# New order of work in two stage fronts, and the unread products taken out, in an eight-core six-layer kernel

## The edit

All five calls of `unread_products` go. In attention, the values' bias is no longer added to the values: ScalarE makes the high part of the values from PSUM, VectorE the low part, and GpSimd adds the bias to the residual rows X, which VectorE waits for ahead of the loop of the tiles. The low parts of the turned rows of groups 2 and 3 go from VectorE to GpSimd. The scores of tile 0 with the keys of group 0 are taken ahead of group 3's projections, and VectorE's maxima ahead of the last low parts of values and queries. In the first top-2 mixture, `up(0, 0..3)` and `up(1, 0)` stand between the turns and the logits; ScalarE's relu and high parts, and VectorE's low parts of step 0, come into the front too; the low parts of the turned rows of groups 2 and 3 go to GpSimd, and the coefficients' turn comes after `down(0)`.

```diff
 # attention, VectorE
-                for g in range(GROUPS):
+                for g in range(3):
                     fr.vector_next(dve, chain, g + 2)
-                    if g + 1 < GROUPS:
-                        low(g + 1, (g + 1) % 2)
-                    project(g, g % 2)
-                for c in range(NC):
+                    if g == 0:
+                        low(1, 1)
+                    low_values(g, g % 2)      # vl = psum - vh
+                    low_keys(g, g % 2)
+                    low_queries(g, g % 2)
+                chunk_max(0, 0)
+                low_keys(3, 1)
+                for c in range(1, NC):
                     chunk_max(0, c)
+                low_values(3, 1)
+                low_queries(3, 1)
+                dve.wait_ge(biased, GROUPS)
 # attention, GpSimd
+                for g in (2, 3):
+                    pool.wait_ge(high_ready, g + 1)
+                    pool.wait_ge(xT_ready, g + 1)
+                    pool.wait_ge(q_ready, g - 1)
+                    nc.gpsimd.tensor_tensor(xl[:, g % 2, :], xT[:, g % 2, :], xh[:, g % 2, :].bitcast(F32), ALU.subtract)\
+                        .then_inc(late_ready, 1)
+                pool.wait_ge(fr.xn_ready, GROUPS)
                 for g in range(GROUPS):
-                    pool.wait_ge(v_done, g + 1)
-                    nc.gpsimd.tensor_copy(vh[:, rows, :], v[:, g % 2]).then_inc(vh_ready, 1)
...
+                    rows = X[:, g * GT:(g + 1) * GT, :]
+                    nc.gpsimd.tensor_tensor(rows, rows, W.bvb[:].unsqueeze(1).to_broadcast([P, GT, D]), ALU.add)\
+                        .then_inc(biased, 1)
 # attention, ScalarE, project(g)
+                    act.wait_ge(v_ready, g + 1)
+                    nc.scalar.activation(vh[:, g * GT:(g + 1) * GT, :]..., psum[:, VB[par], :], ACT.Copy)\
+                        .then_inc(vh_ready, 1)
 # attention, TensorE
-                unread_products(nc, psum, 7, W, 14)
...
+                    if g == 2:
+                        pe.wait_ge(kl_ready, 1)
+                        pe.wait_ge(ql_ready, 1)
+                        pe.wait_ge(high_ready, 3)
+                        scores(0, 0)
-                for done in (kl_ready, ql_ready, v_done):
+                pe.wait_ge(high_ready, GROUPS)
+                for c in range(1, NC):
+                    pe.wait_ge(kl_ready, c + 1)
+                    scores(0, c)
+                for done in (ql_ready, v_done):
                     pe.wait_ge(done, GROUPS)
-                for c in range(NC):
-                    scores(0, c)
 # first top-2 mixture, TensorE
-                    unread_products(nc, psum, 7, W, 12)
-                ro.tensor_front(pe)
-                for c in range(FC):
-                    up(0, c)
+                    ro.tensor_transpose(pe, 0)
+                    ro.tensor_transpose(pe, 1)
+                    ro.tensor_logits(pe, 0)
+                    pe.wait_ge(ro.low_ready, 1)
+                    up(0, 0)
+                    up(0, 1)
+                    ro.tensor_logits(pe, 1)
+                    ro.tensor_transpose(pe, 2)
+                    up(0, 2)
+                    pe.wait_ge(ro.low_ready, 2)
+                    ro.tensor_transpose(pe, 3)
+                    up(0, 3)
+                    ro.tensor_logits(pe, 2)
+                    pe.wait_ge(hf_ready, 1)
+                    up(1, 0)
+                    ro.tensor_logits(pe, 3)
...
+                    if n == 1 and splits is None:
+                        ro.tensor_coef(pe)
+                        pe.wait_ge(ro.late_ready, 1)
 # first top-2 mixture, VectorE
+                    ro.vector_next(dve, chain, 3)
+                    ro.vector_logits(dve, 1)
+                    low(0, 0)
+                    low(0, 1)
+                    ro.vector_logits(dve, 2)
+                    low(0, 2)
+                    ro.vector_logits(dve, 3)
+                    low(0, 3)
+                    dve.wait_ge(ro.logits_used, G)
                 ro.vector_best(chain)
                 ro.vector_second(dve, chain)
-                for c in range(FC):
-                    low(0, c)
```

More of the change, by code:

```diff
@@ L145, in vector_next, with gpsimd_power, gpsimd_root @@
             self.vector_normalize(dve, g)
+    def gpsimd_power(self, pool):
+        self.nc.gpsimd.memset(self.power[:], -0.5).then_inc(self.power_ready, 1)
+        pool.wait_ge(self.power_ready, 1)
+    def gpsimd_root(self, pool, g):
+        nc, part = self.nc, self.group_tiles(g)
+        if not self.known:
+            pool.wait_ge(self.var_ready, g + 1)
+        nc.gpsimd.tensor_scalar(self.veps[:, part], self.mv[:, part, 1], LN_EPS, None, ALU.add)\
+            .then_inc(self.veps_ready, 1)
+        pool.wait_ge(self.veps_ready, g + 1)
+        nc.gpsimd.tensor_tensor(self.rstd[:, part], self.veps[:, part], self.power[:, part], ALU.pow)\
+            .then_inc(self.rstd_ready, 1)
     def gpsimd_rstd(self, pool):
-        nc = self.nc
         if self.turned:
             return
-        nc.gpsimd.memset(self.power[:], -0.5).then_inc(self.power_ready, 1)
-        pool.wait_ge(self.power_ready, 1)
+        self.gpsimd_power(pool)
         for g in range(self.groups):
[L155 to L162, removed]
+            self.gpsimd_root(pool, g)
     def vector_normalize(self, dve, g):
@@ L189, with __init__ @@
 class Router(Front):
-    def __init__(self, ctx, sem, nc, name, X, mv, ident, psum, rank, router_w, router_b, biases=False, known=False, turned=False):
-        super().__init__(ctx, sem, nc, name, X, mv, ident, psum, (0, 1), known, turned)
+    def __init__(self, ctx, sem, nc, name, X, mv, ident, psum, rank, router_w, router_b, biases=False, known=False, turned=False,
+                 banks=(0, 1)):
+        super().__init__(ctx, sem, nc, name, X, mv, ident, psum, banks, known, turned)
         T, G = self.tiles, self.groups
@@ L216, in each, with vector_low, gpsimd_low, vector_logits @@
         return ap.unsqueeze(2).to_broadcast([P, self.tiles, E])
-    def vector_front(self, dve, chain):
[L220 to L234, removed]
+    def vector_low(self, dve, g):
+        dve.wait_ge(self.high_ready, g + 1)
+        self.nc.vector.tensor_tensor(self.xl[:, g, :], self.psum[:, self.banks[g % 2], :],
+                                     self.xh[:, g, :].bitcast(F32), ALU.subtract).then_inc(self.low_ready, 1)
+    def gpsimd_low(self, pool, g):
+        pool.wait_ge(self.xT_ready, g + 1)
+        pool.wait_ge(self.high_ready, g + 1)
+        self.nc.gpsimd.tensor_tensor(self.xl[:, g, :], self.xT[:, g % 2, :], self.xh[:, g, :].bitcast(F32), ALU.subtract)\
+            .then_inc(self.late_ready, 1)
+    def vector_logits(self, dve, g):
+        dve.wait_ge(self.logits_ready, g + 1)
+        self.nc.vector.tensor_tensor(
+            self.lg[:, self.group_tiles(g), :],
+            self.psum[:, self.LOGITS[g % 2], 0:GT * E].rearrange("p (t e) -> p t e", e=E),
+            self.router_b.unsqueeze(1).to_broadcast([P, GT, E]), ALU.add).then_inc(self.logits_used, 1)
+    def vector_front(self, dve, chain):
         self.vector_begin(dve, chain)
-        low(0)
+        self.vector_low(dve, 0)
         for g in range(self.groups):
@@ L240, in vector_front @@
             if g + 1 < self.groups:
-                low(g + 1)
+                self.vector_low(dve, g + 1)
             if g == 0 and self.opening is not None:
                 self.opening.vector_router(dve)
-            add_bias(g)
+            self.vector_logits(dve, g)
             if g == 0 and self.opening is not None:
@@ L310, in sync_bias, with scalar_parts @@
             sp.dma_start(self.bdiag[t * E:(t + 1) * E, t * D:(t + 1) * D], bias).then_inc(self.bias_loaded, 16)
+    def scalar_parts(self, act, g):
+        nc = self.nc
+        if not self.turned:
+            act.wait_ge(self.xt_ready, g + 1)
+        if g >= 2:
+            act.wait_ge(self.logits_ready, g - 1)
+        nc.scalar.activation(self.xT[:, g % 2, :], self.psum[:, self.banks[g % 2], :], ACT.Copy)\
+            .then_inc(self.xT_ready, 1)
+        nc.scalar.activation(self.xh[:, g, :], self.psum[:, self.banks[g % 2], :], ACT.Copy)\
+            .then_inc(self.high_ready, 1)
     def scalar_front(self, act):
-        nc = self.nc
         for g in range(self.groups):
[L316 to L324, removed]
+            self.scalar_parts(act, g)
     def scalar_exp(self, act):
@@ L335, in scalar_coef_rows, with tensor_logits @@
             .then_inc(self.coefT_ready, 1)
-    def tensor_front(self, pe):
[L339 to L353, removed]
+    def tensor_logits(self, pe, g):
+        pe.wait_ge(self.xT_ready, g + 1)
+        if g >= 2:
+            pe.wait_ge(self.logits_used, g - 1)
+        for t in range(GT):
+            tok = slice(t * P, (t + 1) * P)
+            ins = self.nc.tensor.matmul(self.psum[:, self.LOGITS[g % 2], t * E:(t + 1) * E], self.xT[:, g % 2, tok],
+                                        self.router_w, start=True, stop=True)
```

(115 more changed lines are left out.)

54 lines of the change are left out of this document (21 added, 33 removed).

## What the kernel has to compute

```python
x = x + 0.5 * top1_mixture(layernorm(x))      # first mixture
x = x + attention(layernorm(x))               # attention, with q = h@wq.T+bq, k = ..., v = h@wv.T+bv
x = x + 0.5 * top1_mixture(layernorm(x))      # second mixer
x = x + 0.5 * top2_mixture(layernorm(x))      # ffn1: 8 experts, relu, 128 -> 512 -> 128
x = x + gated_delta(layernorm(x))
x = x + 0.5 * top2_mixture(layernorm(x))      # ffn2, on the core's own 512 rows
```

## The kernel as it stood

| | us |
|---|---|
| median of 3 runs (713.8 to 728.84) | 714.99 |
| the profiled execution's own time | 713.55 |
| its span on the slowest core (cores 704.8 to 711.8) | 711.8 |
| PE busy (MATMUL) | 611.9 (86%) |
| DVE busy | 507.6 (71%) |
| ACT busy | 452.2 (64%) |
| POOL busy | 204.1 (29%) |

### Profiler output for the unedited kernel

The page is one execution under the profiler, slowest core; times in us unless marked ns, Lnnn a source line. Parts: engine busy times, 40 slices in busy tenths (PEclk is TensorE's granted clock), DMA queues, the critical chain, the costliest instruction groups (busy, mean ns, idle before and its releaser), DMA issues. The chain is left out here.

```text
span 711.8 us, 14849 instructions; the slowest of 8 cores (704.8 to 711.8 us)
## 1 busy us (share of the span) xinstructions
PE 611.9 (86%) x5683; PEld 498.6 (70%) x5683; DVE 507.6 (71%) x1247; ACT 452.2 (64%) x1073; POOL 204.1 (29%) x263
## 2 busy tenths in 40 slices
PE   3997789999989969999999999799975748766896
PEld 2776668998886758787778778488853637544674
DVE  5598767877764977677887777772469982366895
ACT  2383467667642837888888888555467942334894
POOL 4185830202042951101110110554251010024640
PEclk9999999999998987999999999888877666758998
DMA  6400120000003902111110110000000001060122
GB/s 145 86 1 1 46 74 2 1 1 1 1 1 88 268 0 86 45 52 60 60 59 1 59 60 1 0 1 0 1 3 4 4 4 33 5 202 7 45 45 44
DMA packets 23382, 28.45 MB, mean 40 GB/s; under 512 B 3496, under 2 KB 17552, under 8 KB 22032
## 3 DMA queue, kind: packets, MB, share of 16 engines
q1 hardware_dynamic: 20496, 26.25, 13.1%
q10 hardware_dynamic: 2816, 1.25, 0.7%
HBM read 25.06 MB, written 2.44 MB: 39 GB/s over the span
## 5 line engine op out<-in xcount | busy, mean ns | idle before, releaser
L1465 DVE TENSOR_TENSOR ffn_hl<-ffn_hf,ffn_hh 128x512 fp32r<-128x512 f32 x160 | 121.8, 794 | 46.6 <-ACT ffn_hh L1580 44.7
L1574 ACT ACTIVATE ffn_hf<-psum,b1T 128x512 f32<-128x512 f32 x160 | 108.7, 687 | 29.1 <-PE psum L75 26.7
L1580 ACT ACTIVATE ffn_hh<-ffn_hf 128x512 fp32r<-128x512 f32 x160 | 95.5, 623 | 0.0
L75 PE MATMUL psum<-ffn_xh,ffn_w1h 128*128 128x512 f32 x152 | 62.7, 413 | 3.0 <-DVE ffn_hl L1465 2.0
L75 PE MATMUL psum<-ffn_xh,ffn_w1l 128*128 128x512 f32 x160 | 64.5, 403 | 0.0
L922 DVE TENSOR_TENSOR attn_pTl<-psum,attn_pTh 128x512 fp32r<-128x512 f32 x64 | 42.4, 684 | 29.2 <-ACT attn_pTh L1039 29.1
L75 PE MATMUL psum<-ffn_hh,ffn_w2l 128*128 128x512 f32 x160 | 63.1, 395 | 0.0
L75 PE MATMUL psum<-ffn_hh,ffn_w2h 128*128 128x512 f32 x152 | 60.9, 401 | 0.5 <-DVE ffn_hl L1465 0.5
L75 PE MATMUL psum<-ffn_xl,ffn_w1h 128*128 128x512 f32 x152 | 61.2, 403 | 0.0
L75 PE MATMUL psum<-ffn_hl,ffn_w2h 128*128 128x512 f32 x152 | 59.5, 391 | 0.0
L1039 ACT ACTIVATE attn_pTh<-psum 128x512 fp32r<-128x512 f32 x64 | 36.9, 600 | 31.8 <-PE psum L1115 31.3
(11 more groups left out here) (500 smaller groups left out, 1588.2 us busy)
## 6 DMA issues: line engine op xcount, KB each, us to landing
ffn_coef_rows<-coef_scratch SPq DMA_DIRECT2D x8, 1024.0 KB, 5.5
gd_expert_w<-in_L_ffn_w_dram SPq DMA_DIRECT2D x9, 256.0 KB, 7.1
expert_w<-in_L_ffn_w_dram SPq DMA_DIRECT2D x2, 1024.0 KB, 8.7
expert_w<-in_L_ffn_w_dram SPq DMA_DIRECT2D x8, 256.0 KB, 8.0
ffn_coef_rows<-coef_scratch SPq DMA_DIRECT2D x8, 256.0 KB, 3.9
tap_highs<-attn_tap_high SPq DMA_DIRECT2D x4, 256.0 KB, 2.5
tap_lows<-attn_tap_low SPq DMA_DIRECT2D x4, 256.0 KB, 2.9
taps_high<-tap_highs SPq DMA_DIRECT2D x1, 1024.0 KB, 9.9
```

The lines of the kernel that those rows point to most:

```text
L75: ins = pe_nc.tensor.matmul(out, a, b, start=(start and n == 0), stop=(stop and n == 2), skip_group_check=skip)
L1465: nc.vector.tensor_tensor(hl[:, n % 2, c, :], hf[:, c, :], hh[:, n % 2, c, :].bitcast(F32), ALU.subtract)\
L1574: nc.scalar.activation(hf[:, c, :], psum[:, HB[c], :], ACT.Relu, bias=W.b1T[:, e * FC + c:e * FC + c + 1]).then_inc(hf_ready, 1)
L1580: nc.scalar.activation(hh[:, n % 2, c, :], hf[:, c, :], ACT.Copy).then_inc(hh_ready, 1)
```

## Expected

Attention's front was taken as bound by VectorE and TensorE together, the mixture's choice of experts as a chain on VectorE. Attention 2.5 + mixture 4 - clock 2 = 4.5 us off 714.5 us: 710.0 us, range 705.0 to 715.5.

## Measured

About level: a run takes 0.49% more time than it did.

The changed kernel took 717.49 us in the median of 9 runs (713.49 to 764.73), the kernel before 713.8 us beside it; the ratio is 1.0049 with a 95% interval of 1.0031 to 1.0067, so it is slower by 0.5%, some 3.5 us.

The account below looks back on a forecast made before the run.

Parts of the forecast that it names:

- Attention gains about 2.5 us before the clock: Attention's front: 1.4 us of VectorE's low parts to GpSimd, about 1.1 us from scores and maxima ahead of last low parts.
- Five of eight first triples move into idle time: Top-2 mixture's front: five of eight triples between first `up` and first `down` move where TensorE idled 4 of 14 us.
- the low parts of step 0 ahead of the choice: Top-2 mixture's front, VectorE: four low parts of step 0, 2.8 us, are done before the choice of experts.
- the choice ends as before or a little sooner: Top-2 mixture's front: the choice of experts stays a chain on VectorE, ending near 274.6 us or a little sooner.
- The sum of 4 us: Top-2 mixture's front: gain counted from the moved triples, step 0's early low parts and two low parts leaving VectorE.
- The clock costs 2 us: Both fronts: without unread products TensorE enters at 1.2 GHz; 2 us charged in all, mostly in attention's first groups.
- strongest way to the other side: Both fronts: TensorE stays at 1.2 GHz throughout, 10 us more against 6.5 us gained, about 718 us; no separate chance given.

## Afterwards

### Why the prediction was wrong

The forecast was 710.0 us, 4.5 us faster; it came out 717.49 us, 3.5 us slower.

**The main cause.** In the top-2 mixture the front does not end with the first products but with the first combination, for which the coefficients (the weights of the chosen experts) have to be turned, copied, stored to DRAM and read back as rows. The change made those rows late: five triples of first products stand in TensorE's queue ahead of the last logits, low parts of hidden rows stand on VectorE ahead of the choice of experts, and without the unread products the front's first 12 to 18 us ran at 1.2 GHz. The coefficients came 25.9 us after the front's start instead of 21.5, the first combination at 34.5 us instead of 29.9. TensorE stood still meanwhile, first 1.3 to 2.7 us for the coefficients' turn, then 0.6 to 2.0 us on six cores and 3.40 and 3.56 us on the two slowest, which came back at 1.2 GHz; the stage from its front to its last low part, which had been 201.2 to 201.5 us on all cores, became 201.0 to 206.7 us. The slowest core sets the time. Shown by: with the old mixture front put back the ratio to the kernel before was 0.9960 instead of 1.0049; with the rows loaded early (from other numbers, so that the output is wrong), and all else late and cold, 0.9987; with the choice of experts, and the turn and copy of the coefficients, on time in the new kernel, 0.9962. With the choice on time but the turn and the copy left behind other work, the first combination was at 35.9 us and the ratio 1.0047.

**The clock's part.** The same kernel with the unread products put back took 711.63 us, ratio 0.9961, though its first combination was still 3.0 us late. So the loss takes both: late rows, and the unread products gone, with which the front's first 14 us had a mean granted clock of 0.76 instead of 0.53. The order mended, or the products put back, gives about 0.9% back; in the old order taking the products out cost 0.15% (-0.2% to +0.5%). With them back TensorE's idle time before the rows was at most 2.60 us, and one core of eight came out of it under full clock instead of three. How the two share it is not settled further: the unread products also brought attention's first exponential 0.95 us forward (22.8 us instead of 23.7), and part of the gain of that kernel's profiled execution lay in gated delta, whose code is the same and which varied between 202 and 206 us in one execution of the kernel before, with the granted clock at 0.81 in part of it on the four cores that took longest.

The Trainium skill, in "TensorE: Matmul & The Clock Gate", section "HAM oscillation — how this bites in real kernels", tells of a TensorE that waits for a DMA, is throttled in the wait and starts its next work cold. The traces agree: products were 0.43 us apart after the waits of 3.40 and 3.56 us, and 0.23 us apart after one of 0.67 us on a core that stayed at full clock.

Point by point:

- *Attention gains about 2.5 us before the clock.* Right in its sign, too large in its size. Before the clock, that is with the unread products back, the first exponential came 1.5 us sooner and attention to VectorE's first weighing in the next layer took 1.1 us less. In the changed kernel the exponential came 0.6 us sooner, and attention as a whole gained nothing by that mark (166.2 us against 166.1) and 0.9 us by ScalarE's first weighing. The last query low part, put behind the maxima, was done 25.0 us after the front's start instead of 20.1, and the next scores waited 2.42 us for it.
- *Five of eight first triples move into idle time, and the low parts of step 0 ahead of the choice; the choice ends as before or a little sooner.* This is the step that failed. The triples stood in the queue ahead of the logits that the choice waits for, so the choice ended 4.4 us later, and the four low parts gained nothing, as the first `down`, 2.2 us earlier in the mean, was not the end of the front. The sum of 4 us counted busy time moved; the chain through DRAM was not followed at all, although the kernel before already shows VectorE waiting 2.11 us for it.
- *The clock costs 2 us.* This term failed too. 2 us lies inside what was measured in the old fronts (the unread products out alone: +0.15%, interval -0.2% to +0.5%), but taking them out cost 0.9%, more than 6 us, where it met the new order. The prediction's strongest way to the other side was 718 us, with TensorE at 1.2 GHz through both fronts. The time was near, which is in part luck: the same cold fronts in the old order cost 0.15%, and the late rows that made the loss are not in it.
- *Not seen: GpSimd starts an expert's first low part one high part sooner.* VectorE's addition to the totals, which meets it at five changes of expert, took 1.02 us instead of 1.46, and that took 2.3 us off the top-2 mixture (159.3 to 157.0 us, also between two kernels that both have the old front and no unread products) and is the likely source of 0.8 us in the last one, which was not isolated. Without it the change would have cost about 3 us more, an estimate that adds up these two.

### What to carry to other kernels

Before work is moved ahead "into idle time" of an engine, look up what the next instruction of its queue releases, and follow that to the end of the stage, the trips through DRAM too: products put ahead of the logits were free for TensorE and cost the whole chain behind them. A value that goes a long way should be started first, and each turn and copy on its way stands in a queue of its own: with the choice made early but its turn and copy left behind other work nothing was won. And where the slowest core sets the time, a new wait costs more than its mean: it was several times as long on some cores as on others, and the long ones cost the clock as well.

### What the runs showed of the hardware

- The trip of 64 KB of coefficients: from the issue of the store to the issue of the load 1.5 us on every core of the kernel before, and 1.5 to 4.4 us in the changed one (mean 2.2); from there to the landing of the rows 5.3 and 5.1 us in the mean (4.3 to 6.6 by core). These differences between cores are part of why the waits differed. The Trainium skill, in "DMA: Bandwidth & Descriptors", section "Latency and other measured facts", puts the fixed cost of a DMA at about 2 us, most of it the round trip to the memory; the store of the kernel before, 1.5 us, is somewhat under it, and the 4.4 us on one core of the changed kernel is over twice as long; no run shows what held it up there.
- The clock after a wait went with how long TensorE had been idle in it. In the changed kernel's wait for the rows, five cores with 0.57 to 1.99 us of idle time had a granted clock of 1.00 over the 8 us from the first combination, one with 2.02 us had 0.79, and two with 3.40 and 3.56 us had 0.57. In the kernel with the choice first the idle time was 3.39 to 5.20 us, and all eight cores had 0.57 to 0.79.
- An addition on VectorE was held up by a subtraction on GpSimd. The same addition of 128x512 numbers took 0.69 us where no such subtraction ran, 1.46 us where one ended 0.92 us after its start, and 1.02 us where one ended 0.47 us after its start; it was done 0.55 us after the subtraction's end each time.
- A cold front alone cost little. With the unread products out of the kernel before, the mixture's first 14 us ran at a mean of 0.50 instead of 0.75, and its whole stretch took 201.5 us instead of 201.3.
- The logits' small products are dear for what they do: eight of 8 columns took 0.95 us at full clock and 1.71 us at 1.2 GHz, about what four 512-column products take (0.23 and 0.43 us apart).
- Taking 47 products that nothing reads out of old fronts changed the time by less than could be measured; out of new ones, by 0.9%. What such products are worth is no property of theirs, but of what waits behind them.
